# Moving the chunks of the relative term to other steps of a fused attention loop

### What is the reference?

```python
scores = jnp.einsum('bhid,bhjd->bhij', q, k)
rel = jnp.einsum('bhid,pd->bhip', q, rel_key)
rel_idx = jnp.clip(j - i + p - 1, 0, p - 1)
bias = jnp.take_along_axis(rel, jnp.broadcast_to(rel_idx[None, None], (b, h, s, s)), axis=3)
logits = jnp.where(causal[None, None], (scores + bias) * scale, -jnp.inf)
attn = jax.nn.softmax(logits, axis=-1)
out = jnp.einsum('bhij,bhjd->bhid', attn, v)
```

### Which lines change?

Nothing but the two tables changes. Of the odd chunks, all but the third and fifth move; of the even ones, the last four. The slots are still given out in the order of TensorE's work.

```diff
-    ODD_AT = {0: 0, 2: 1, 4: 2, 7: 3, 9: 4, 12: 5, 14: 6, 16: 7}
-    EVEN_AT = {20: 0, 21: 1, 23: 2, 24: 3, 26: 4, 27: 5, 29: 6, 30: 7}
+    ODD_AT = {1: 0, 3: 1, 4: 2, 5: 3, 9: 4, 11: 5, 13: 6, 14: 7}
+    EVEN_AT = {20: 0, 21: 1, 23: 2, 24: 3, 27: 4, 29: 5, 31: 6, 32: 7}
     ACT_ODD = {1, 3, 5, 7}
     ACT_EVEN = {1, 4, 6}
 
 
     PV_AT = [6, 7, 8, 10, 12, 15, 16, 18, 20, 22, 25, 26, 28, 30, 34, 35, 36, 38]
```

### What did one profiled run look like?

One profiled execution on the slowest core, in us unless ns is written; L12 is line 12 of the kernel. 1 busy time (PEld: TensorE's weight loads), 2 busy tenths in 40 slices (PEclk: granted clock), 3 DMA queues, 4 the chain that ended last, 5 costly groups with the idle time before them and its releaser, 6 DMA issues. The chain is left out here.

```text
span 859.5 us, 15416 instructions
## 1 busy us (share of the span) xinstructions
PE 677.0 (79%) x6160; PEld 401.2 (47%) x6160; DVE 576.2 (67%) x1102; ACT 554.5 (65%) x663; POOL 288.2 (34%) x187
## 2 busy tenths in 40 slices
PE   0586623889889889898898888989647989899893
PEld 0333212445344344344444444534435868687682
DVE  6699932667767667667777676766462666868645
ACT  0355511777777777777878776769354777768662
POOL 8033419035062080260630803500016134171712
PEclk9887765799999999899999998999858999999997
DMA  3333562014123123141231220400510000000001
GB/s 60 75 111 114 164 198 48 29 29 114 44 60 87 38 61 81 29 111 33 76 83 39 75 68 29 114 1 2 192 41 2 2 1 1 1 25 1 0 26 49
DMA packets 38899, 49.67 MB, mean 58 GB/s; under 512 B 7330, under 2 KB 30450, under 8 KB 36402
## 3 DMA queue, kind: packets, MB, share of 16 engines
q1 hardware_dynamic: 38826, 48.66, 21.0%
HBM read 36.71 MB, written 11.94 MB: 57 GB/s over the span
## 5 line engine op out<-in xcount | busy, mean ns | idle before, releaser
L976 ACT ACTIVATE probs<-p_s 128x1024 f32<-128x1024 f32 x288 | 287.0, 1027 | 123.9 <-DVE p_s L903 47.9
L797 PE MATMUL p_s<-q_sb,k_sb 96*128 96x384 bf16 (+2 forms) x960 | 177.6, 307 | 40.2 <-ACT probs L976 37.9
L903 DVE TENSOR_TENSOR p_s<-p_s,even_b 128x512 f32<-128x512 f32 (+1 forms) x160 | 125.5, 802 | 79.1 <-PE p_s L797 64.2
L841 PE MATMUL p_o<-probs,v_sb 128*32 128x128 f32 (+3 forms) x1920 | 163.1, 449 | 0.9 <-ACT o_acc L995 0.4
L760 POOL TENSOR_SCALAR_AFFINE_SELECT even_b<-even_b 128x2048 f32<-128x2048 f32 x32 | 75.4, 2358 | 247.3 <-ACT even_b L988 241.4
L797 PEld LDWEIGHTS p_s<-q_sb,k_sb 96*128 96x128 bf16 x960 | 69.9, 100 | 152.2 <-ACT probs L976 82.0
L818 PE MATMUL p_s<-q_rows,rel_w 72*128 72x64 bf16 x2048 | 87.3, 200 | 29.8 <-ACT probs L976 21.9
L818 PEld LDWEIGHTS p_s<-q_rows,rel_w 72*128 72x128 bf16 x2048 | 78.0, 103 | 60.6 <-ACT probs L976 30.9
L1406 PE MATMUL p_z<-hid_hi,h_hi 128*128 128x512 f32 x256 | 102.2, 399 | 1.8 <-POOL hid_lo L1322 1.8
L1409 PE MATMUL p_z<-hid_lo,h_hi 128*128 128x512 f32 x256 | 101.1, 395 | 0.0
L915 DVE TENSOR_TENSOR p_s<-p_s,odd_b 128x512 f32<-128x512 f32 x96 | 65.0, 695 | 43.9 <-PE p_s L797 43.8
(11 more groups left out here) (154 smaller groups left out, 877.6 us busy)
## 6 DMA issues: line engine op xcount, KB each, us to landing
k_sb<-k_dram SPq DMA_DIRECT2D x48, 192.0 KB
q_sb<-q_dram SPq DMA_DIRECT2D x16, 576.0 KB
q_rows<-qr_dram SPq DMA_DIRECT2D x42, 192.0 KB
x_all<-in_L_attn_x_dram SPq DMA_DIRECT2D x8, 512.0 KB, 4.6
q_dram<-q_parts SPq DMA_DIRECT2D x12, 256.0 KB, 3.2
k_dram<-k_parts SPq DMA_DIRECT2D x12, 256.0 KB, 3.6
qr_dram<-q_turned SPq DMA_DIRECT2D x12, 256.0 KB, 3.4
h_nat<-in_L_ffn_h_w_dram SPq DMA_DIRECT2D x2, 1024.0 KB, 9.1
```

The lines of the kernel that those rows point to most:

```text
L797: last = nc.tensor.matmul(slot[:, c:c + n * BLK], k_sb[hg][:, h * S + j * BLK:h * S + (j + 1) * BLK], ap(q_sb[hg], at, [[HG * S, KROWS], [ ...
L841: last = nc.tensor.matmul(p_o[32 * h:32 * h + 32, at:at + blocks * BLK], v_sb[hg][:, j, h * 32:(h + 1) * 32], probs[n % PBUFS][:, h, col * ...
L903: last = nc.vector.tensor_tensor(cols, cols, even_term(h, NEAR[g], run), ALU.add)
L976: nc.scalar.activation(probs[m % PBUFS][:, hp * 2:hp * 2 + 2, :].rearrange("p h c -> p (h c)"), p_s[SLOT_OF["scores", n]][:, :], ACT.Exp, ...
```

### How fast was the old version?

| | us |
|---|---|
| median of 3 runs | 859.16 (854.48 to 859.55) |
| profiled execution, its own time | 861.25 |
| profiled execution, span | 859.5 |
| TensorE matmuls busy | 677.0 (79%) |
| VectorE busy | 576.2 (67%) |
| ScalarE busy | 554.5 (65%) |
| GpSimd busy | 288.2 (34%) |

### Did it help?

New time over old: 1.0249, so slower.

The changed kernel takes 880.22 us (median of 4, 879.45 to 881.85) against 858.44 us: the ratio is 1.0249, 95% interval 1.0221 to 1.0277, so it is slower by 21.8 us. The forecast was 861 us, no change within 1%, with 848 to 874 us. A run more than 1.5% above the fastest of its kernel is left out of the ratios.

A forecast was written before the change was run, and what follows sets the result against it. TensorE, busy in some 50 of about 57 us per unit, was taken as closest to setting the pace. 859 minus 8 to 16 plus 7 to 13 gave 861 us, no change within 1%, range 848 to 874 us.

The forecast's parts named there:

- the wait for the masks: At seven unit boundaries the next unit's first add waits about 1.9 us for GpSimd's masks, costing 7 to 13 us.
- The gain from taking the pile-ups apart: Seven places per unit no longer share a step with V products, feeding ScalarE more evenly: 8 to 16 us gained.
- TensorE's waits for ScalarE: In the attention loop, about 6 us per unit waiting for score slots; a sixth to a third was to return.

### Why was the prediction wrong?

The kernel got slower by 21.8 us (858.4 to 880.2), and no change was forecast. A chunk is a piece of the relative term that TensorE makes in one of the three PSUM slots which it shares with the scores, and that VectorE or ScalarE then copies out. The main cause is where the late even chunks went, not that they are late for the masks: the last two were moved into steps 31 and 32, where VectorE sums up the outputs of a head group (31) and TensorE transposes them (32), so that VectorE can normalise them at step 33. With the even chunks alone moved the kernel took 873.8 us, 1.53% over the kernel before, out of 2.49% for the whole change. With only the seventh even chunk put back from step 31 to 30 and the second odd one from step 3 to 2, the loss fell to 1.01%.

**The step that failed: the new places were priced at nothing.** The forecast priced two things, the gain where chunks no longer share a step with products with V and the wait for the masks, and did not ask what already stands at the new steps. The trace of the kernel before had it: at a unit's end VectorE's sum at 374.49, TensorE's transposes at 375.62 and the next adds form one chain, and the copy of the last chunk was over at 374.57, as that chain began. In the changed kernel the chunk stands inside this chain. Its products wait for a slot that the exponential of step 31 frees, that exponential waits for an add behind the sum, and the transposes wait behind the products in TensorE's order: they start 2.20 us after the sum's end, before 0.05 us. The chunk's copy then delays normalising and the add of step 33. From the sum to that add it takes 5.42 us in place of 2.99, and steps 30 to 35 of a unit take 8.71 us in place of 6.87. The Trainium skill, page "TensorE: Matmul & The Clock Gate", Part 2, says of the weight load's overtaking that "The MATMULs themselves stay in program order"; the trace agrees, with those 2.20 us.

**The gain from taking the pile-ups apart (8 to 16 us): mis-sized.** Seven places per unit were freed of this sharing (an eighth, at step 20, keeps it). The forecast was that this gives back a sixth to a third of the 6 us per unit that TensorE waits for ScalarE. Steps 8 to 30 became only 0.68 us shorter per unit, about 5 us over eight units; where no stretch at 1.2 GHz falls there, 0.39 us (33.73 to 33.34). Steps 11 and 12 show why: in the kernel before, the sixth odd chunk and products with V share step 12, and from the exponential of step 11 to that of 12 it takes 0.92 us, from there to that of 13 2.61; with the chunk at step 11 it takes 1.72 and 1.81. Both make 3.53 us. The chunk's time moved by one step and was not saved. TensorE's waits for ScalarE, read as room that an even order would fill, grew: those in front of relative products from 15.2 to 25.3 us in the same 285 us.

**The wait for the masks (7 to 13 us): there, but it did not set the time.** GpSimd masks the even chunks, and the next unit's first add waits for all of them. The forecast put that wait at about 1.9 us and its cost at 1 to 2 us at each of seven boundaries. In the changed kernel VectorE waits 1.83 us there, at three of the seven boundaries, 5.4 us in all. Before the change the add waited 0.91 us at that place anyway, for its scores. From the exponential of step 35 to that of step 2, a boundary of the changed kernel takes 5.10 us with the wait for the masks and 4.73 without, so the wait costs 0.37 us and not 1 to 2. With half of the masking left out, and the wait gone at all seven, the boundaries take 4.73 or 4.74 us, and the kernel took 879.4 us. So both terms of the forecast were too large, with opposite signs, and they nearly cancelled as forecast, which was luck; the sum failed because the largest term was missing.

**TensorE's clock.** The trace has 18 stretches at 1.2 GHz in the loop in place of 10, among them one at step 4 or 5 of every unit after the first, behind a wait of TensorE of 1.36 us in the unit looked at. The eight transposes of a head group take 1.95 us in such a stretch and 1.07 us outside one. The Trainium skill, page "TensorE: Matmul & The Clock Gate", Part 1, says that "the default state is throttled, and activity releases the throttle"; the trace agrees, as the added stretches follow TensorE's added waits. It is tempting to give them half of the loss, for a unit with more of them is longer. But with products repeated at steps 4 and 32, which kept TensorE busy there and left 9 stretches, the kernel took 879.3 us, and the loop in its trace was still 16.5 us longer than before the change. It was 3.0 us shorter than the changed kernel's: part of what the clock gave was lost again, some of it to the masks, whose wait then stood at all seven boundaries. In steps 30 to 35 the order alone makes 1.1 of the 1.84 us (7.96 to 6.87 without a stretch), the stretches the rest. So the stretches add to the loss, but they are not the main cause.

**What is settled and what is open.** That the end of the unit carries most of the loss is measured. That it does so by the chain above is read from the traces. With the two chunks put back and half of the masks left out the transposes start 0.51 us after the sum and steps 30 to 35 take 7.69 us, which bears it out in part. The part of the odd chunks is the rest, about 1%, and is not isolated: one odd chunk moved from step 2 to 3 in the kernel before changed nothing (858.6 us), although its transposes too started 2.20 us after the sum and steps 2 to 8 took 0.7 us more in its trace, as fewer stretches at 1.2 GHz gave that back. The kernel with the two chunks put back and half of the masks left out still took 869.1 us, with 10 stretches as before the change. Its trace is longer at the last even chunk's copy at step 32 (4.06 us from the sum to the add of step 33) and from the exponential of step 0 to that of step 3, where the first odd chunk now stands at step 1 (5.93 us in place of 4.95); putting these back was not tried. Nor was the repeat of products together with halved masks, so what the clock alone would give is not known.

### What carries over to other kernels?

Before work is moved to a slot that looks empty by one criterion (here: no products with V), list what every engine does in that slot, the engines that copy and sum up above all. Work of an in-order engine that waits for a buffer holds back everything behind it, so a chunk inside a chain of dependent steps costs its wait on top of its length: here the chain from the sum to the add of step 33 grew by 2.43 us, and by 1.07 us where the chunk no longer waited. And a visible wait is priced by what takes it away: the wait for the masks and the low clock were both real, but without the one, or with 9 of the 18 stretches of the other gone, the kernel took 879.4 and 879.3 us in place of 880.2.

### What did the runs show of the hardware?

More matmuls took less time: with 64 matmuls added where TensorE waited, its busy time fell from 687.1 to 678.3 us, since 9 stretches at 1.2 GHz in place of 18 were left in the loop. The eight transposes of a head group show the two levels, 1.95 and 1.07 us. And the clock follows small moves: with one chunk moved by one step 6 stretches in place of 10 were left in the trace, and the mean granted clock was 0.910 to 0.922 in its ten runs, 0.902 to 0.912 in 13 runs of the kernel before. That was enough to give back what the move cost where it stood.
